# An inverse transform's first products with a doubled moving operand

### Which function is being tuned?

```python
xp = jnp.pad(x, ((0, 0), (0, 0), (PAD, PAD), (PAD, PAD)))
xfft = jnp.fft.rfft2(xp, norm='ortho')
...
W = cal_wfft_ortho(weight, n, cout, cin)   # I - 2 V solve(V^H V + eps, V^H), per frequency
zfft = W @ xfft
...
z = jnp.fft.irfft2(zfft, norm='ortho')
z = z[:, :, PAD:-PAD, PAD:-PAD] + bias[:, None, None]
return x + z            # x inside z is the group-normalised one
```

### What was edited?

Each of the 18 products of the first contraction takes its 64 table columns twice, through a view with a stride of zero, and writes 128 columns: the first copy where it was written before, the second over the 64 columns that follow. The next product writes those again. The sixth product's second copy lies in columns 384 to 447 of the bank, which nothing reads. All else is as it was.

```diff
                             for i in range(6):
                                 k = 6 * j + i
-                                ins = pe.matmul(S1[u % 2][:, i * 2 * H:(i + 1) * 2 * H],
+
+                                ins = pe.matmul(S1[u % 2][:, i * 2 * H:(i + 2) * 2 * H].rearrange("p (a n) -> p a n", a=2),
                                                 y_t[0:2 * N, q % 2, k, (b % BQ) * C:(b % BQ + 1) * C],
-                                                i1[:, 0 if k < NK2 - 2 else 1, :], start=True, stop=True)
+                                                spread(i1[:, 0 if k < NK2 - 2 else 1, :], 1, 2), start=True, stop=True)
                             ins.then_inc(s_s1, 1)
```

### What does the profiler show before the change?

The page is one execution under the profiler, slowest core; times in us unless marked ns, Lnnn a source line. Parts: engine busy times, 40 slices in busy tenths (PEclk is TensorE's granted clock), DMA queues, the critical chain, the costliest instruction groups (busy, mean ns, idle before and its releaser), DMA issues. The chain is left out here.

```text
span 2967.4 us, 88651 instructions
## 1 busy us (share of the span) xinstructions
PE 2588.7 (87%) x37953; PEld 2130.1 (72%) x37953; DVE 1929.5 (65%) x3883; ACT 1390.7 (47%) x3469; POOL 503.7 (17%) x872
## 2 busy tenths in 40 slices
PE   4977959899998999899987787979888889979999
PEld 4955725666565778787775766767777678869999
DVE  6843438797978858568497969798788771013333
ACT  1423413434353656566664545546556556732222
POOL 0003402131210111111110101112232222410000
PEclk7968989998999999999987978889898999977777
DMA  5283485240511447384460707151132153546662
GB/s 186 86 142 73 74 164 159 63 165 35 171 39 20 84 98 139 76 153 94 96 125 12 143 7 138 36 110 56 56 114 66 56 163 109 162 112 169 171 164 94
DMA packets 562597, 309.97 MB, mean 104 GB/s; under 512 B 484616, under 2 KB 495496, under 8 KB 561368
## 3 DMA queue, kind: packets, MB, share of 16 engines
q1 hardware_dynamic: 520896, 183.58, 29.8%
q0 software_dynamic: 41312, 120.73, 12.4%
HBM read 162.85 MB, written 141.30 MB: 102 GB/s over the span
## 5 line engine op out<-in xcount | busy, mean ns | idle before, releaser
L1473 DVE SCALAR_TENSOR_TENSOR arena<-arena,psum 128x512 f32<-128x512 f32 (+2 forms) x608 | 398.9, 719 | 343.6 <-PE psum L1060 343.6
L1434 DVE TENSOR_TENSOR arena<-arena 128x960 f32<-128x960 f32 (+24 forms) x480 | 399.6, 833 | 16.6
L1429 DVE TENSOR_TENSOR arena<-arena 128x960 f32<-128x960 f32 (+8 forms) x600 | 382.9, 688 | 8.2
L1060 PE MATMUL psum<-arena 32*128 32x64 f32 x9280 | 313.8, 282 | 12.3 <-ACT arena L1246 9.7
L1039 PEld LDWEIGHTS psum<-arena 32*32 32x32 f32 x9280 | 167.0, 139 | 219.2 <-issue 214.9
L1060 PEld LDWEIGHTS psum<-arena 32*128 32x128 f32 x9280 | 291.8, 196 | 35.5 <-ACT arena L1246 21.0
L1001 PE MATMUL psum<-arena 128*32 128x256 f32 (+1 forms) x3696 | 264.8, 379 | 35.2 <-DMA arena<-plain 27.3
L1207 ACT COPY arena<-arena 32x128 f32<-32x128 f32 (+2 forms) x608 | 243.9, 401 | 92.1 <-DVE arena L1484 71.6
L1039 PE MATMUL psum<-arena 32*32 32x64 f32 x9280 | 190.5, 235 | 100.3 <-DVEq L1465 93.3
L940 POOL COPY arena<-arena 128x512 f32<-128x512 f32 (+2 forms) x160 | 86.2, 587 | 865.5 <-ACT arena L1207 865.5
L1106 PE MATMUL psum<-arena 128*128 128x160 f32 x1160 | 202.1, 318 | 30.8 <-ACT arena L1286 30.5
(11 more groups left out here) (122 smaller groups left out, 4789.5 us busy)
## 6 DMA issues: line engine op xcount, KB each, us to landing
blocks<-arena POOLq DMA_DIRECT2D x145, 256.0 KB, 2.3
arena<-blocks SPq DMA_DIRECT2D x290, 128.0 KB, 2.9
kept<-arena POOLq DMA_DIRECT2D x145, 256.0 KB, 3.1
arena<-kept SPq DMA_DIRECT2D x145, 256.0 KB, 2.9
xhat<-arena SPq DMA_DIRECT2D x32, 580.0 KB, 14.6
arena<-xhat SPq DMA_DIRECT2D x580, 32.0 KB, 2.6
yhat<-arena POOLq DMA_DIRECT2D x290, 64.0 KB, 2.5
arena<-x SPq DMA_DIRECT2D x8, 2048.0 KB, 9.7
```

The lines of the kernel that those rows point to most:

```text
L1060: ins = pe.matmul(upd_bank(u, c)[:, L * t:L * t + L], rows.rearrange("p q r m -> p (q r m)"), real_half(rows), start=t == 0, stop=t == n - 1)
L1429: ins = dve.tensor_tensor(pr, spread(R[:, t, :, :, j], 3, 2 * w_), both, ALU.mult)
L1434: link(dve.tensor_tensor(rest, rest, pr[:, :, h], op))
L1473: ins = dve.scalar_tensor_tensor(old, old, K["mask"][:, piv:piv + 1], upd_bank(u, c)[:, 0:L * n].rearrange("p (t n) -> p t n", n=L), ALU.m ...
```

### What were the times without the change?

| | |
|---|---|
| median of 3 runs | 2982.59 us (2951.32 to 2991.19) |
| profiled execution, its own time | 2969.26 us |
| its span | 2967.4 us |
| mean granted TensorE clock | 0.886 |
| PE busy | 2588.7 us, 87% |
| PEld busy (weight loads) | 2130.1 us, 72% |
| DVE busy | 1929.5 us, 65% |
| ACT busy | 1390.7 us, 47% |
| L1561 PE, 68x128 weights, 64 columns | x1152, 168.6 us, mean 318 ns |
| L1561 PEld | x1152, 165.9 us, mean 233 ns |

### What did the forecast say?

TensorE was taken to bound the last stage. Its records at full clock, 129 + 77 + 38 = 244 us against 320, save 76 us at most; 8 are given back, so 2983 - 68 = 2915 us, range 2895 to 2955.

### Faster or slower?

Faster: a run takes 1.5% less time than it did.

| | before | after |
|---|---|---|
| median | 2979.12 us (4 runs, 2951.32 to 2991.19) | 2905.88 us (4 runs, 2898.95 to 2930.80) |
| profiled execution, its own time; span | 2969.26; 2967.4 us | 2906.49; 2904.7 us |
| mean granted clock, whole kernel | 0.886 | 0.907 |
| up to the first product of the inverse | 2640.17 us | 2643.96 us |
| inverse, from there to the end | 327.23 us | 260.74 us |

The medians lie 73 us apart. The ratio, which rests on undisturbed runs alone, is 0.9849 (95% interval 0.98 to 0.9899), so the change makes the kernel faster by 1.5%, within 2% and less than the medians give. Up to the inverse the two profiled executions differ by 3.8 us the other way: the whole difference of the traces is the 66.5 us of the inverse.

The account below looks back on a forecast made before the run.

Parts of the forecast that it names:

- What bounds the stage: Last stage, 2640 to 2967 us: TensorE is the bound, PE busy 320.24 of 327 us, waits chained through PE pieces alone.
- The surplus columns are free: Changed line: the weight load sets the pace, 112 ns a record, so 64 more columns directly cost about nothing.
- The clock follows the columns: Inverse: half-empty products seem to count as little work; with 128 columns the clock stays at its upper level nearly throughout.
- The step that failed: Start of the inverse: 72 records of the changed line alone, 15.59 us without a clock rise, suggest half-empty products count little.
- The size: Inverse: PE time falls from 320 to 244 us, 76 us at most; 8 given back, so 68 us for the kernel.
- a fall or two: Inverse: possible drops of the clock, which with the start at the lower clock give back 8 us.
- The other side: Changed line: load and stream overlap less well, 53 ns more a record, clock still unsteady, 3063 us; slower by over 2%: 0.05.

### Why was the prediction right, and where its argument was not?

- **The main cause.** The change adds work and makes the kernel faster because TensorE's granted clock in the inverse rises from 0.75 to 0.96: the same 2208 records of PE take 254 us where they took 320, and the stage, from its first product to the end, 260.7 us where it took 327.2. The stages ahead differ by 3.8 us between the two profiles. Five kernels that differ in nothing but the streamed columns bear it out, one profile each: with 32 columns in the first product the stage took 380.9 us (clock 0.63), with 64 it took 327.2 (0.75), with 64 and the last product widened to 128 it took 283.7 (0.88), with 96 266.2 (0.93), with 128 260.6 (0.96). The medians of the kernels go along: against the kernel before, timed beside them, 47 us more with 32 columns, 38 less with the last product widened, 67 less with 96 and 69 less with 128.
- **What bounds the stage.** The prediction said TensorE, in a chain of nothing but its pieces. That held: after the change the waits of PE there are one of 16.0 us for the load of `yhat` ahead of the first product, where it was 16.1 before, and one of 0.2 us, although DMA share rose from 0.58 to 0.72.
- **The surplus columns are free.** The prediction took this from records with 64, 96 and 128 columns that followed each other at nearly the same distance, 112, 109 and 109 ns. Measured: 36 records take 4.07 us with 128 columns, 4.02 with 64. The limit was measured too: with 192 they take 5.94 us, the stage's clock is 0.95, and the kernel is where it was before (ratio 1.0024). That the pace below 128 is the weight load's is the reading of these distances; no run changed the weights. The Trainium skill ("TensorE: Matmul & The Clock Gate", section "LDWEIGHTS (loading the stationary operand)") has a load take the number of its columns divided by 1.2 GHz, 107 ns for 128 columns, whatever the rows. The traces agree with the clock up (111 to 113 ns a record); with it down, a record took 213 ns (7.68 us for 36), so the pace follows the granted clock.
- **The clock follows the columns.** The prediction expected that with 128 columns the clock would stay up nearly throughout. That was the bet, and it held: 238.84 of the stage's 260.74 us passed at the full clock without a break. Leaving out half of the 64 columns was the sharpest test: less work, and 54 us more in the stage. The Trainium skill ("TensorE: Matmul & The Clock Gate", section "What's actually happening") calls the lower clock the default, which activity releases. The rows agree in direction, with a distinction: PE was busy for all of 2808 to 2812 us before the change at a clock of 0.50, and so the profile's busy share is no measure of that activity.
- **The step that failed.** The prediction took the stage's first 72 records, 15.59 us at half clock, as a sign that half-empty products count as little work. With 128 columns they took 15.70 us, with 96 15.65, at half clock all the same, and with 192 columns, where the stream itself sets the pace, 23.38 us. With 64 to 128 columns the clock rose 18.0 to 19.2 us after the first product, at the end of the 11 transposes that follow or up to 1.1 us behind them, and with 192 columns 25.0 us after it, within the transposes. So the start says nothing on the number of columns. To raise the clock and to keep it up are two things here: records of 128 columns did not raise it in 15.70 us, and records of the same form ran with it up for the rest of the stage, between transposes and last products. The right evidence was the alternation of 4.02 and 7.68 us later on. Why the start stays slow, be it the 68 rows in use where a transpose has 128, or the idle time before it, no run tells.
- **The size.** Forecast for the stage: 76 us at most, 8 of them given back at the start and in a fall or two, 2915 us for the kernel. Measured in the stage: 66.5 us. The start alone gave back 9: 15.70 us went by for 72 records, which are 8.1 us at full clock, and 2.52 us for 11 transposes, which are 1.2; no fall came after it. The medians give 2905.88 against 2979.12, inside the range of 2895 to 2955. That they lie 73 us apart, more than the 66.5 us of the stage, belongs to the scatter of the runs. The chance of 0.66 for more than 2% was rather high (0.29 was given to a change within 2%): the ratio of the comparison is 0.9849, within 2%, that of the twin without the stride-zero view 0.9801, with an interval on both sides of 2%. The stages before the inverse scatter by 34 us among six profiles, and 66.5 us is only 7 us more than 2% of the kernel, so the side of 2% on which the ratio falls is in part luck.
- **The other side** that the prediction named, load and stream that overlap less well at 128 columns (53 ns more a record, 3063 us), did not come: a record took 1.4 ns more.

### What carries over to other kernels?

Where PE is busy without a break and yet its granted clock swings between half and full, look for records whose columns stream in less time than the weight load takes, and compare the distance from record to record with that of fuller ones: columns that do not change the distance are free room. Filling it with columns that are written over bought the higher clock here; going past it, to 192 columns, cost as much as the clock gave, and trimming columns to "save work" may slow a stage down. The fall may show in the full work behind the thin one, so judge the stage's clock as a whole, and time the stage from its own first instruction if the rest of the kernel scatters.

### What was not expected of the hardware?

- Less work took longer: with 32 of 64 columns left out of the first product the stage went from 327.2 to 380.9 us.
- When only the last product had been widened, the thin records ran at full clock in 27 of the 29 images after the start (3.99 us for 36 records of 64 columns), and in every second or third image fuller pieces behind them at half (0.85 for 0.44 us).
- At the start of the stage 72 records of 192 columns, back to back for 23.38 us, did not bring the clock from 0.50. It came up 1.6 us after the first of the 128x108 transposes behind them; in the kernels with 64 to 128 columns it was 2.4 to 3.6 us after it. The cause is open.
